# New places for the aj rows, the score rows, the attention turns and the statistics in a graph network of four layers

### What is the reference?

```python
x = _layernorm(x + _L0_gnn_ref(x, adj, ...))    # five small graph convolutions on the first 25 nodes
x = _layernorm(x + _L1_gnn_ref(x, adj, ...))    # attention
x = _layernorm(x + _L2_gnn_ref(x, adj, ...))    # ((1 + eps) x + adj x) W1, relu, W2
x = _layernorm(x + _L3_gnn_ref(x, adj, ...))    # (epsilon x + adj x) W1, RMS norm, silu, W2

# layer 1
z = einsum('bni,oi->bno', x, W) + bW
ai = einsum('bno,ko->bnk', z, wai) + bai
aj = einsum('bno,ko->bnk', z, waj) + baj
e = ai + swapaxes(aj, 1, 2)
e = where(e >= 0, e, 0.2 * e)
att = where(adjs > 0, e, MASKED)
att = softmax(concatenate([att, sink], -1), -1)[:, :, :n]
return einsum('bnm,bmo->bno', att, z)
```

### Which lines change?

On TensorE the aj rows stand two aggregation steps later; the first attention turn of the next graph stands behind the first hidden tile of layer 3 instead of ahead of it; the fourth stands behind the row of the RMS norm. On ScalarE and VectorE the third and fourth exponentials, the fourth score row, the last exponentials, the sink's argument, the denominators, the attention sums of the first tiles and the statistics and the normalization of the next graph's x move to other places. No instruction is added or dropped, except that the sink's argument is written by a function of its own.

```diff
@@ -852,7 +852,7 @@
                     step_2(k, 0)
                 for k in range(4, NT):
                     step_2(k, 1)
-                    if k == 4 and not last:
+                    if k == 6 and not last:
                         aj_rows(b + 1, False)
                 for h in range(2):
                     a_ready(b, 2, h)
@@ -869,13 +869,11 @@
                     agg_step(b, 3, k, 0)
                 for k in range(4, 6):
                     agg_step(b, 3, k, 1)
-                if not last:
-                    turn_att(b + 1, 0)
                 a_ready(b, 3, 0)
                 for m in range(HT3):
                     hidden_tile(b, 3, 0, m)
-                    if not last and m == 4:
-                        turn_att(b + 1, 1)
+                    if not last and m in (0, 4):
+                        turn_att(b + 1, m // 4)
                 if not last:
                     turn_att(b + 1, 2)
                 for k in range(6, NT):
@@ -883,9 +881,9 @@
                 rms_sum(b, 0)
                 for k in range(6, NT):
                     agg_step(b, 3, k, 1, None, range(1, 2))
+                rms_row(b, 0)
                 if not last:
                     turn_att(b + 1, 3)
-                rms_row(b, 0)
                 a_ready(b, 3, 1)
                 for m in range(HT3):
                     hidden_tile(b, 3, 1, m)
@@ -1018,35 +1016,36 @@
                         diag_hi(b, 1)
                 agg_hi(b, 2, 1)
                 if not last:
-                    for t in range(3):
+                    for t in range(2):
                         exp(b + 1, t)
                 for m in range(HT2):
                     relu(b, 1, m)
-                if not last:
-                    exp(b + 1, 3)
+                    if m == 0 and not last:
+                        exp(b + 1, 2)
                 for t in tiles(0):
                     x_high(b, 2, t, buf)
                 if not last:
+                    exp(b + 1, 3)
                     exp(b + 1, 4)
                 for t in tiles(1):
                     x_high(b, 2, t, buf)
                 if not last:
-                    for t in range(5, NT):
-                        exp(b + 1, t)
+                    exp(b + 1, 5)
+                    exp(b + 1, 6)
+                agg_hi(b, 3, 0)
+                if not last:
+                    exp(b + 1, 7)
                     sink_exp(b + 1)
-                agg_hi(b, 3, 0)
-                if not last:
-                    turn_hi(b + 1, 0)
                 for m in range(HT3):
                     square(b, 0, m)
-                    if not last and m == 4:
-                        turn_hi(b + 1, 1)
+                    if not last and m in (0, 4):
+                        turn_hi(b + 1, m // 4)
                 if not last:
                     turn_hi(b + 1, 2)
                 agg_hi(b, 3, 1)
+                silu(b, 0, 0)
                 if not last:
                     turn_hi(b + 1, 3)
-                silu(b, 0, 0)
                 silu(b, 0, 1)
                 for m in range(HT3):
                     if m + 2 < HT3:
@@ -1124,9 +1123,9 @@
                     x_low(b, 1, t, buf)
                 for k in range(4, NT):
                     diagonal(b, k)
+                rstd_of(b, 1, 1)
                 if not last:
                     rstd_of(b + 1, 0, 1)
-                rstd_of(b, 1, 1)
                 for t in tiles(1):
                     x_low(b, 1, t, buf)
                 for t in range(NT):
@@ -1269,7 +1268,7 @@
                 nc.vector.scalar_tensor_tensor(out=own, in0=aj_row2[:], scalar=shift[:, t:t + 1],
                                                in1=aj_row[:], op0=ALU.add, op1=ALU.max).then_inc(s_leaky, 1)
                 dve.wait_ge(s_leaky, b * NT + t + 1)
-                if t > 0:
+                if t > 0 and t != 3:
                     negated_top(b, t - 1)
                 nc.vector.tensor_tensor_reduce(out=own, in0=own, in1=neg_mask[:], scale=1.0, scalar=-3.0e38,
                                                op0=ALU.add, op1=ALU.max, accum_out=top[:, t:t + 1]).then_inc(s_masked, 1)
@@ -1281,9 +1280,11 @@
                 nc.vector.tensor_scalar(neg_top[:, t:t + 1], top[:, t:t + 1], floor[:, t:t + 1], -1.0,
                                         ALU.max, ALU.mult).then_inc(s_top, 1)
 
-            def denominators(b):
+            def sink_arguments(b):
                 dve.wait_ge(s_top, (b + 1) * NT)
                 nc.vector.tensor_tensor(sink_arg[:], floor[:], neg_top[:], ALU.add).then_inc(s_sink_arg, 1)
+
+            def denominators(b):
                 dve.wait_ge(s_exp, (b + 1) * NT)
                 dve.wait_ge(s_sink, b + 1)
                 nc.vector.tensor_tensor(den[:], total[:], sink[:], ALU.add).then_inc(s_den0, 1)
@@ -1324,16 +1325,14 @@
                 agg_lo(b, 1, 0)
                 turn_col_lo(b, 0, 0)
                 turn_col_lo(b, 1, 0)
-                if not last:
-                    statistics(b + 1, 0, 0, 1 - buf)
                 turn_col_lo(b, 2, 0)
                 turn_col_lo(b, 3, 0)
                 if not last:
-                    normalize(b + 1, 0, 0, 1 - buf)
+                    statistics(b + 1, 0, 0, 1 - buf)
                 turn_col_lo(b, 4, 0)
                 turn_col_lo(b, 5, 0)
                 if not last:
-                    attention_sums(b + 1, range(2), 1 - buf)
+                    normalize(b + 1, 0, 0, 1 - buf)
                 if not first:
                     residual(b - 1, 3, 1, 1 - buf)
                 turn_col_lo(b, 6, 0)
@@ -1350,13 +1349,14 @@
                 turn_col_lo(b, 2, 1)
                 agg_lo(b, 1, 1)
                 if not last:
-                    attention_sums(b + 1, range(2, 4), 1 - buf)
-                    statistics(b + 1, 0, 1, 1 - buf)
+                    attention_sums(b + 1, range(4), 1 - buf)
                 residual(b, 1, 1, buf)
                 turn_col_lo(b, 3, 1)
+                turn_col_lo(b, 4, 1)
                 statistics(b, 1, 1, buf)
-                turn_col_lo(b, 4, 1)
                 turn_col_lo(b, 5, 1)
+                if not last:
+                    statistics(b + 1, 0, 1, 1 - buf)
                 normalize(b, 1, 1, buf)
                 turn_col_lo(b, 6, 1)
                 if not last:
@@ -1369,16 +1369,19 @@
                 if not last:
                     aj_copy(b + 1)
                 if not last:
-                    for t in range(4):
+                    for t in range(3):
                         scores(b + 1, t)
                 agg_lo(b, 2, 1)
+                if not last:
+                    negated_top(b + 1, 2)
                 residual(b, 2, 0, buf)
                 statistics(b, 2, 0, buf)
                 if not last:
-                    score_mask(b + 1, 4)
+                    score_mask(b + 1, 3)
                 normalize(b, 2, 0, buf)
                 if not last:
-                    scores(b + 1, 4, True)
+                    scores(b + 1, 3, True)
+                    scores(b + 1, 4)
                 residual(b, 2, 1, buf)
                 statistics(b, 2, 1, buf)
                 if not last:
@@ -1388,14 +1391,14 @@
                     scores(b + 1, 5, True)
                     scores(b + 1, 6)
                     scores(b + 1, 7)
+                    sink_arguments(b + 1)
+                agg_lo(b, 3, 0)
+                if not last:
                     denominators(b + 1)
-                agg_lo(b, 3, 0)
-                if not last:
-                    turn_lo(b + 1, 0)
                 for m in range(1, HT3):
                     add_square(b, 0, m)
-                    if not last and m == 4:
-                        turn_lo(b + 1, 1)
+                    if not last and m in (1, 5):
+                        turn_lo(b + 1, m // 4)
                 if not last:
                     turn_lo(b + 1, 2)
                 mean_square(b, 0)
@@ -1425,6 +1428,9 @@
             aj_copy(0)
             for t in range(NT):
                 scores(0, t)
+                if t == 2:
+                    negated_top(0, 2)
+            sink_arguments(0)
             denominators(0)
             for k in range(NT):
                 turn_lo(0, k)

```

More of the change, by code:

```diff
@@ L1033, in graph @@
                 if not last:
-                    for t in range(5, NT):
-                        exp(b + 1, t)
-                    sink_exp(b + 1)
+                    exp(b + 1, 5)
+                    exp(b + 1, 6)
                 agg_hi(b, 3, 0)
                 if not last:
-                    turn_hi(b + 1, 0)
+                    exp(b + 1, 7)
+                    sink_exp(b + 1)
                 for m in range(HT3):
                     square(b, 0, m)
-                    if not last and m == 4:
-                        turn_hi(b + 1, 1)
+                    if not last and m in (0, 4):
+                        turn_hi(b + 1, m // 4)
                 if not last:
@@ L1390, in graph @@
                     scores(b + 1, 7)
```

(8 more changed lines are left out.)

### What does the profiler show before the change?

How to read it: one execution, slowest core, us unless ns; L and a number is a source line. 1 busy time by engine, 2 the same in 40 slices (tenths; PEclk the granted TensorE clock), 3 DMA queues, 4 the chain that set the end, 5 groups by cost and what they waited for, 6 DMA issues and landing times.

```text
span 3027.1 us, 39239 instructions
## 1 busy us (share of the span) xinstructions
PE 2807.9 (93%) x14026; PEld 2347.0 (78%) x14026; DVE 2104.3 (70%) x4707; ACT 1349.4 (45%) x2500; POOL 940.7 (31%) x1120
## 2 busy tenths in 40 slices
PE   4728999999999999999999999999999999999997
PEld 4627787888888787878878787877878788787886
DVE  3276678686867768586876859587786868677534
ACT  0232544536363453636354363535446363544524
POOL 1113234232333324233423423332342323333230
PEclk8959999999999999999999999999999999999998
DMA  4013040210304021120403022040402203040100
GB/s 135 6 69 126 1 140 1 78 62 24 117 1 139 1 85 55 42 98 1 139 1 114 27 69 71 5 136 1 140 1 74 67 20 120 1 139 1 55 15 15
DMA packets 205490, 180.92 MB, mean 60 GB/s; under 512 B 17616, under 2 KB 186992, under 8 KB 205296
## 3 DMA queue, kind: packets, MB, share of 16 engines
q1 hardware_dynamic: 197728, 177.06, 18.2%
q10 hardware_dynamic: 7568, 1.34, 0.3%
HBM read 161.17 MB, written 17.19 MB: 59 GB/s over the span
## 4 chain that ended last, share of the span: by engine, by line
PE 46%; DVE 34%; issue 5%; DMA 4%; ACT 3%; POOL 2%; SPq 1%; DVEq 0%; POOLq 0%; ACTq 0%
PE bank L764 15%; PE bank L780 14%; DVE att L1269 5%; DVE att L1274 4%; DVE stat L1218 4%; DVE sq_sum L1241 4%; PE bank L724 3%; PE bank L726 3%; PE bank L725 3%; PE bank L675 3%; DVE mt_lo L1176 2%; DVE scratch L1257 2%; DVE x_even L1233 2%; DVE x_odd L1233 2%; DVE a_lo L1190 2%
## 5 line engine op out<-in xcount | busy, mean ns | idle before, releaser
L780 PE MATMUL bank<-W,hid 128*128 128x256 f32 x3072 | 707.9, 381 | 10.7 <-ACT hid L987 10.7
L780 PEld LDWEIGHTS bank<-W,hid 128*128 128x128 f32 x3072 | 578.7, 191 | 97.1 <-issue 17.0
L724 PE MATMUL bank<-mt_hi,x_hi 128*128 128x512 f32 x1536 | 632.5, 412 | 0.0
L726 PE MATMUL bank<-mt_hi,x_lo 128*128 128x512 f32 x1536 | 603.5, 393 | 0.0
L725 PE MATMUL bank<-mt_lo,x_hi 128*128 128x512 f32 x1536 | 601.5, 392 | 0.0
L1300 DVE TENSOR_TENSOR sq_sum<-sq_sum,scratch 128x512 f32<-128x512 f32 x224 | 155.1, 692 | 376.1 <-ACT scratch L982 376.1
L764 PE MATMUL bank<-a_hi,W_hi 128*128 128x512 f32 x768 | 331.1, 431 | 24.6 <-DVE a_lo L1190 24.6
L726 PEld LDWEIGHTS bank<-mt_hi,x_lo 128*128 128x128 f32 x1536 | 289.6, 189 | 63.9
L919 ACT ACTIVATE mt_hi<-bank 128x512 fp32r<-128x512 f32 x256 | 152.5, 596 | 416.7 <-PE bank L689 416.7
L724 PEld LDWEIGHTS bank<-mt_hi,x_hi 128*128 128x128 f32 x1536 | 290.9, 189 | 58.3 <-issue 4.9
L725 PEld LDWEIGHTS bank<-mt_lo,x_hi 128*128 128x128 f32 x1536 | 291.4, 190 | 50.2
(11 more groups left out here) (137 smaller groups left out, 4718.4 us busy)
## 6 DMA issues: line engine op xcount, KB each, us to landing
att<-in_adj SPq DMA_DIRECT2D x128, 512.0 KB, 8.1
adj_col<-in_adj SPq DMA_DIRECT2D x256, 256.0 KB, 3.0
out<-x_even SPq DMA_DIRECT2D x64, 128.0 KB, 2.7
out<-x_odd SPq DMA_DIRECT2D x64, 128.0 KB, 2.8
x_even<-in_x SPq DMA_DIRECT2D x56, 128.0 KB, 4.6
x_odd<-in_x SPq DMA_DIRECT2D x56, 128.0 KB, 3.7
G<-in_L_gnn_W SPq DMA_DIRECT2D x2, 2560.0 KB, 13.8
W_f<-in_L_gnn_W SPq DMA_DIRECT2D x1, 1024.0 KB, 9.1
```

The lines of the kernel that those rows point to most:

```text
L724: nc.tensor.matmul(dst[:], hi, mt_hi[:, k, cols], start=k == 0, stop=False)
L726: mm = nc.tensor.matmul(dst[:], lo, mt_hi[:, k, cols], start=False, stop=done)
L780: mm = nc.tensor.matmul(out_bank[t // 2][:, t % 2 * D:(t % 2 + 1) * D], src[:, t * P:(t + 1) * P], W2[:, m, :], start=(m == 0 and t % 2 == ...
```

### What were the times without the change?

| what | before |
|---|---|
| median of 3 runs | 3025.85 us (3023.73 to 3031.58) |
| the profiled execution's own time | 3028.88 us |
| its span | 3027.1 us |
| PE busy | 2807.9 us, 93% |
| DVE busy | 2104.3 us, 70% |
| ACT busy | 1349.4 us, 45% |
| POOL busy | 940.7 us, 31% |
| mean granted clock of PE | 0.977 |

### What did the forecast say?

TensorE bounds the steady graphs and only its named waits can be won; the terms sum to 2.8 us a graph, 42 us over 15 graphs, some lost where VectorE stays behind: 2986 us, range 2964 to 3014 us.

### Faster or slower?

New time over old: 0.983, so faster.

| what | before | after |
|---|---|---|
| median | 3026.69 us (3023.73 to 3031.58) | 2975.63 us (2974.62 to 2977.28) |
| ratio to before | 1 | 0.983, 95% interval 0.9813 to 0.9847 |
| the profiled execution's own time | 3028.88 us | 2977.28 us |
| its span | 3027.1 us | 2975.5 us |
| PE busy | 2807.9 us, 93% | 2804.8 us, 94% |

What follows compares the result with a forecast made beforehand.

Steps and rivals of the forecast that it cites:

- The aj rows: TensorE's wait for aj: TensorE 2.7 us later, aj 1.4 us later, wait down to about 0.3 us, 1.5 us a graph won.
- The moved statistics and sums: VectorE ahead of aj: four sums of about 0.5 us added, partly hidden by statistics not awaiting their load; aj 1.4 us later.
- The a_lo waits: TensorE's waits for a_lo: 0.8 us won ahead of layer 2's second half, 0.1 us ahead of layer 3's hidden tiles.
- The silu and the RMS row: Both come ahead of an attention turn, so TensorE waits less: 0.4 us a graph won.
- The other side: Slow case: aj 3.5 us later, a_lo held back 1.5 us, turn banks 1 us later; 3053 us, chance of slower 0.05.

### Why was the prediction right, and where its terms were off?

The main cause: VectorE's chain (attention sums, aj, the copy of the aj rows, score rows, a_lo, the low part of the aggregate that layer 2 multiplies) sets when TensorE can go on at two places of each graph, and the change fits the two orders to each other at both. A score row of 3.5 us leaves the way to a_lo of layer 2's second half, and two aggregation steps of 2.7 us fill the time in which TensorE waited for aj. With only the score row put back the kernel took 3032.39 us, with only the aj rows put back 3027.45 us, against 2975.63 us with both and 3026.69 us before: in this kernel each of the two carries the whole gain of 51 us.

The two do not need each other in the same way. The later aj rows by themselves cost 33 us (3059.91 us), as TensorE then only waits longer for a_lo. The new places of the score row, the exponentials, the turns, the silu and the RMS row by themselves won 30 us (2996.58 us), and the later aj rows on top of them another 28.6 us (2967.96 us). That is the fastest kernel measured, and it leaves the statistics and attention sums where they were before. Their move, the third part of the change, cost time in each of the three pairs that differ in it: 14.6 us beside the later aj rows alone, 31 us beside the score row's group alone, and 8 us with both.

- **The total.** Forecast were 2.8 us a graph and 2986 us; measured are 3.4 us and 2975.63 us, inside the range. From one steady graph to the next it is 3.7 us, 174.25 us before and 170.51 us after. The direction of each term held, but the terms were priced as if they could be added, and that was not so. Two things that the sum left out nearly cancel, so that part of the fit is luck: the waits for turn banks, 16.9 us in 14 graphs or 1.2 us a graph, went, and x_lo now costs 1.1 us a graph.
- **The aj rows.** The forecast had TensorE come to them 2.7 us later, aj written 1.4 us later, the wait down from 1.85 to 0.3 us, and 1.5 us won. In the traces, against the first matmul behind the RMS row, TensorE came only 1.3 us later, aj 0.9 us later, and the wait stayed at 1.46 us. The step that failed is that of TensorE's arrival: it left out 0.85 us of waits for turn banks (TensorE waiting until VectorE has read them) in that graph, which vanished, and with the time lost around them the two make 1.2 of the 1.4 us. As they are TensorE's time too, the gain was there all the same: 2.7 us of work moved into the stretch, which grew by 0.9 us, are 1.8 us in that graph, and 2.1 us as the mean of the 14 graphs. The sum had a small slip as well: it took 1512.71 us, when the instruction that writes aj started, for the time at which TensorE may go on, and the rows started 0.28 us later. By its own terms the wait would be 0.6 us and the gain 1.3 us.
- **The clock behind the aj wait.** The forecast had no such term. In the kernel before, the granted clock fell to 0.50 behind the wait of 1.85 us in 5 of the 14 graphs; there the stretch from the aj rows to the first hidden tile took 7.6 us instead of 6.0. Most of these 1.6 us was hidden, as TensorE then waited 0 to 0.9 us for a_lo instead of 1.2 to 1.6. Behind the wait of 1.46 us in the kernel after it fell in none.
- **The moved statistics and sums.** The forecast took their lateness for a cost hidden in part, and it was a cost: with them alone put back the kernel took 2967.96 us, 8 us less than after. The bank waits that they removed came back and cost nothing, as TensorE would have waited for aj in that time. A part of the cost is that the last eight sums ahead of aj take 6.85 us together in every graph, and took 6.42 us before; that more of them now fall beside GpSimd's work is the likely reason, which no run shows by itself.
- **The a_lo waits.** Forecast were 0.9 us a graph, and the listed waits fell by (22.3 - 6.3) / 14 = 1.1 us. But their list is no price for the score row: put back, it made that wait 3.96 us and lost 57 us.
- **The silu and the RMS row.** Forecast 0.4 us, and the wait of 0.54 us is gone from the list. That edit wasn't run alone.
- **What was given back.** With VectorE's slack of 3.27 us ahead of layer 2's second residual used up, x_lo comes later against TensorE, and the aggregation ahead of layer 3's hidden tiles takes 20.40 us instead of 19.28. The forecast had no such term. Another order of ScalarE, with x_hi ahead of the fifth exponential, might win it back; it wasn't tried.
- **The other side.** The forecast's slow case, aj late and a_lo held back, did not come about, but parts of the change do lead there: with the aj rows moved alone the kernel took 3059.91 us, with the statistics and sums moved as well 3074.49 us. The fourth score row's new place is what keeps the change from it.

The runs also corrected the theory that the waits of TensorE are only VectorE's lateness passed on: it gave the later aj rows alone no gain, and they cost 33 us, since a wait of 3.70 us is followed by matmuls at half the clock.

### What carries over to other kernels?

Where two engines wait for each other in turns, a listed wait isn't the price of an edit: mark an event that both kernels share, measure from it to each engine's next handover, and ask which engine's own work fills that stretch. In this kernel the work moved ahead of a wait on TensorE only paid once the other engine's next handover was moved up too; check the two together, and put each back alone, which also finds the part that isn't worth having. And price a wait on TensorE with what the clock does behind it, in all graphs and not in one: here the time behind a wait of 1.85 us differed by 1.6 us from graph to graph.

### What did the runs show of the hardware?

Over the 14 graphs of each kernel, TensorE's granted clock stayed at 1.00 behind the waits of 0.45 and 1.46 us in the kernel after. It fell to 0.50 in every graph behind the waits of 3.70, 3.96 and 4.10 us in the kernels with the aj rows moved alone, with the score row put back and with the aj rows put back, with matmuls of 512 columns 0.43 us apart, for 1.3 to 2.8 us of loss each time. Behind the wait of 1.85 us it did either: it fell in 5 of 14 graphs of the kernel before, and in 6 of 14 with the score row's group alone. One of the five, TensorE's timeline and a window around it:

```profile
640.90 2.50 PE L702 MATMUL bank<-ident,aj 128*128 128x128 f32 x16 [1.85 <-DVE aj L1247]
643.05 0.78 PE L724 MATMUL bank<-mt_hi,x_hi 128*128 128x512 f32 x1
643.62 0.63 PE L725 MATMUL bank<-mt_lo,x_hi 128*128 128x512 f32 x1
```

```profile
642.90:645.00 2.10, 2.10 (x8) 1.72 (x7) 2.10 (x5) 0.00 (x0) 0.00 (x0) 0.50 0.00 0
```

In the graph at 1512.99 us, behind a wait of the same 1.85 us, the same sixteen matmuls took 2.05 us instead of 2.50 us and the clock stayed at 1.00. The Trainium skill, "TensorE: Matmul & The Clock Gate", Part 1 on the clock gate, states two states, 1.2 GHz for an idle engine and 2.4 GHz for a busy one; the two levels of 0.50 and 1.00 agree.

VectorE's attention sums took 0.41 to 0.43 us each where GpSimd rested (four in a row from 1472.53 us in the kernel before, where GpSimd has no work from 1470 to 1475 us), and twice that where GpSimd worked without a break. VectorE's timeline, kernel after, and the window around the second row:

```profile
1464.70 0.41 DVE L1240 SCALAR_TENSOR_TENSOR sq_sum<-x_even,v_rows 128x256 f32<-128x256 f32 x1
...
1483.22 0.84 DVE L1240 SCALAR_TENSOR_TENSOR sq_sum<-x_even,v_rows 128x256 f32<-128x256 f32 x1
```

```profile
1480.00:1489.00 9.00, 8.35 (x37) 6.57 (x35) 8.79 (x19) 1.72 (x3) 8.73 (x10) 1.00 0.00 0
```

GpSimd is busy for 8.73 of 9 us there. The Trainium skill, "GPSIMD Engine Reference", section Specifications, states that GpSimd shares its SBUF interfaces with VectorE and contends with VectorE instructions that have two SBUF inputs, as these have; the doubling agrees with it. Eight such sums stand just ahead of aj in this graph. Six took 0.84 to 0.86 us, one 1.38 us, and the last, which began when GpSimd had ended, 0.42 us, so where the other engine's work falls is part of when aj comes. No run took it away.
